# Gated delta attention in 128 pipelined units: helpers cut into single operations, each with waits of its own, and another order on all engines

## The edit

No product of TensorE changes its shape or number. Helpers that held several operations are cut into single ones, each with the waits that it needs: `taps` into nine `tap`, `level_keys` into `keys`, `decayed`, `next_suffix`, `next_prefix`, `masked` into `masked`, `filled`, `turned_first`, `next_w` into `less` and `turned`, `softplus_rest` into two, `decay_sizes` and `decay_logs` into four, `squares` and `guess_squares` into three each, `features` into `roots_of`, `dots_of`, `denominator`, `inverse_denominator`, `cosines`, `cosine_feature`, `lengths`. Some waits are added (`level_product` now waits for `ks` as well, `filled` raises a counter behind its waits). Then all four orders are new:

- VectorE: masked(D,5), errors(B), inverse_out(E), tap(A,KEY,1), tap(A,KEY,2), softplus_kept(C), tap(A,KEY,3), softplus_rest(C), less(D,1), turned(D,1), gated(E), next_suffix(C,0), decayed(C,0), filled(D,5), next_prefix(C,0), keys(C,1), decayed(C,1), less(D,2), next_suffix(C,1), tap(A,VALUE,1), turned(D,2), next_prefix(C,1), keys(C,2), decayed(C,2), next_suffix(C,2), masked(C,0), keys(C,3), next_prefix(C,2), less(D,3), decayed(C,3), next_suffix(C,3), masked(C,1), next_prefix(C,3), keys(C,4), filled(C,0), next_suffix(C,4), turned(D,3), decayed(C,4), keys(C,5), next_prefix(C,4), filled(C,1), less(D,4), tap(A,VALUE,2), turned(D,4), decayed(C,5), tap(A,QUERY,1), tap(A,VALUE,3), tap(A,QUERY,2), masked(C,2), tap(A,QUERY,3), filled(C,2), decay_input(B), less(D,5), masked(C,3), masked(C,4), filled(C,3), turned_first(C), filled(C,4).
- TensorE: projection(A,KEY), value_guess(B), inverse_queries(E), turn_values(C), gate_product(E), product_t(D,1), outputs(E), product_x(D,1), projection(A,VALUE), sums(B), product_t(D,2), turn_sums(B), product_x(D,2), projection(A,QUERY), level_product(C,0), product_t(D,3), level_product(C,1), product_x(D,3), out_projection(E,0), product_t(D,4), level_product(C,2), out_projection(E,1), level_product(C,3), turn_features(B), product_x(D,4), hidden_layer(B), product_t(D,5), level_product(C,4), second_layer(B), level_product(C,5), product_x(D,5), spread(B).
- ScalarE: silu(B) of key and value, squares(B) of key and value, silu(B) of query, log_tables, first_tap(A,KEY), decay_sizes(C), squares(B) of query, inverse_out(E), decay_parts(C), error_squares(B), copy_t(D,1), decay_logs(C), decay_positive(C), guess_squares(B), error_sizes(B), squared(E), gate(E), decays(C), sums_out(B), copy_t(D,2), turned_sums(B), first_tap(A,VALUE), values(C), first_tap(A,QUERY), copy_t(D,3), gate_tables, copy_t(D,4), turned_features(B), hidden(B), scaled(E,0), scaled(E,1), copy_t(D,5), beta_and_amp(B).
- GpSimd: keep_smalls(D), fresh_suffix(D), bring_taps(A), bring_gates(E), decay_scale(C), unit_smalls(C), added(F,0), added(F,1), first_inverse(D), scaled_masks(C), own_product(B), add_positive(C), softplus_sum(C), own_scores(C), roots_of(B), denominator(B), dots_of(B), norm_part(E,0), inverse_denominator(B), norm_part(E,1), cosines(B), cosine_feature(B), bring_decays(B), norm_part(E,2), scaled_queries(D), lengths(B), norm_part(E,3).

The cuts, as the diff has them for the helpers that the prediction speaks of most (the orders are those above):

```diff
-                def level_keys(C, l):
...
+                def keys(C, l):
                     i, s = C.i, 2 ** l
...
                     wait_count(dve, sems["level_ps"], nth(C, LEVELS, l + 1) - LEVELS)
+                    dve.wait_ge(sems["suf_step"], nth(C, LEVELS - 1, l))
+                    nc.vector.tensor_tensor(lower(ks[:, l - 1, :], s), lower(qkv[i][:, KEY, :], s), lower(suf[:, :], s), ALU.mult).then_inc(sems["ks_ready"], 1)
...
+                def next_prefix(C, l):
+                    s = 2 ** l
+                    dve.wait_ge(sems["kq_ready"], nth(C, LEVELS, l + 1))
+                    dve.wait_ge(sems["suf_step"], nth(C, LEVELS - 1, l + 1))
...
+                def filled(C, l):
+                    dve.wait_ge(sems["level_ps"], nth(C, LEVELS, l // 2 * 2 + 2))
...
+                    dve.sem_inc(sems["dve_held"], 1)
...
-                def features(B, E):
+                def roots_of(B):
...
+                    step.settle(2)
...
                     if E:
                         squared(B, E)
+                        gate(E)
                     if C:
                         decays(C)
...
+                    if l > 0:
+                        pe.wait_ge(sems["ks_ready"], nth(u, LEVELS - 1, l))
                     pe.wait_ge(sems["kq_ready"], nth(u, LEVELS, l + 1))
...
```

More of the change, by code:

```diff
@@ L2427, in pool_step @@
                     if C:
+                        decay_scale(C)
+                        unit_smalls(C)
+                    if F:
+                        added(F, 0)
+                        added(F, 1)
+                    if D:
+                        first_inverse(D)
+                    if C:
+                        scaled_masks(C)
+                    if B:
+                        own_product(B)
+                    if C:
                         add_positive(C)
-                    if B:
-                        bring_decays(B)
-                    if C:
                         softplus_sum(C)
                         own_scores(C)
+                    if B:
+                        roots_of(B)
+                        denominator(B)
+                        dots_of(B)
+                    if E:
+                        norm_part(B, E, 0)
+                    if B:
+                        inverse_denominator(B)
+                    if E:
+                        norm_part(B, E, 1)
+                    if B:
+                        cosines(B)
+                        cosine_feature(B)
+                        bring_decays(B)
+                    if E:
+                        norm_part(B, E, 2)
                     if D:
@@ L2436, in pool_step @@
                     if B:
-                        own_product(B)
-                    if C:
-                        unit_smalls(C)
-                        scaled_masks(C)
-                    if B:
-                        features(B, E)
-                    if E and not B:
-                        for k in range(NORMS + 1):
-                            norm_part(B, E, k)
+                        lengths(B)
+                    if E:
+                        norm_part(B, E, 3)
                 run_units(pool, pool_step)
@@ L2525, in level_keys @@
[L2525 to L2536 removed]
+                        dve.wait_ge(sems["pre_step"], nth(C, LEVELS - 1, l))
@@ new lines, in vector_step @@
+                    if C:
+                        next_suffix(C, 1)
+                    if A:
+                        tap(A, VALUE, 2, 1)
+                    if D:
+                        turned(D, 2)
+                    if C:
+                        next_prefix(C, 1)
+                        keys(C, 2)
+                        decayed(C, 2)
+                        next_suffix(C, 2)
+                        masked(C, 0)
+                        keys(C, 3)
+                    if E and not B:
+                        mean_squares(E)
@@ L2631, in vector_step @@
-                    if A:
-                        taps(A, VALUE, 2)
-                        taps(A, QUERY, 3)
+                        turned(D, 3)
+                    if C:
+                        decayed(C, 4)
+                        keys(C, 5)
+                        next_prefix(C, 4)
+                        filled(C, 1)
+                    if D:
+                        less(D, 4)
+                    if A:
+                        tap(A, VALUE, 2, 2)
+                    if D:
+                        turned(D, 4)
```

368 lines of the change are left out of this document (204 added, 164 removed).

## What the kernel has to compute

```python
q, k, v = (short_conv(x @ W.T, conv) for W, conv in ...)     # causal conv of 4 taps, then silu
v_hat = k @ Wsv.T;  e = v_hat - v
s = stack([sqrt(sum(e*e)), sum(abs(e)), 1 - cos(v_hat, v)])  # three features per token and head
beta = sigmoid(mlp_b(s));  amp = mlp_a(s)
g = -exp(A_log) * softplus(k/norm(k) * amp + dt_bias)        # log decay per channel
for t in range(T):                                           # state S of 128 x 128 per head
    S = S * exp(g_t);  S = S + k_t (v_t - k_t S) * b_t;  o_t = q_t S
o = rmsnorm(o) * norm_w * sigmoid(x @ Wg1.T @ Wg2.T + bg2)
x = x + o @ Wo.T
```

## Baseline

| what | value |
|---|---|
| median of 3 runs | 6828.59 us (6823.12 to 6834.34) |
| the profiled execution's own time | 6820.04 us |
| its span, first to last instruction | 6818.1 us |
| busy share of the span | PE 83%, DVE 76%, POOL 51%, ACT 50% |
| mean granted TensorE clock | 0.925 of full speed |

### One profiled run, no edit

One profiled execution on the slowest core, in us unless ns is written; L12 is line 12 of the kernel. 1 busy time (PEld: TensorE's weight loads), 2 busy tenths in 40 slices (PEclk: granted clock), 3 DMA queues, 4 the chain that ended last, 5 costly groups with the idle time before them and its releaser, 6 DMA issues. The chain is left out here.

```text
span 6818.1 us, 198567 instructions
## 1 busy us (share of the span) xinstructions
PE 5675.2 (83%) x67832; PEld 3928.4 (58%) x67833; DVE 5205.6 (76%) x11007; ACT 3437.5 (50%) x7228; POOL 3491.6 (51%) x5415
## 2 busy tenths in 40 slices
PE   5878999888458889898898988989889889688583
PEld 4757888655235555555555555555555555577342
DVE  6966777652358898888888898988988898555564
ACT  2324444312136566666666666666666566476121
POOL 2320000030337777877778787787777777400303
PEclk9989999899779999999999999999999999898697
DMA  1000000112310000000000000000000000001213
GB/s 35 0 17 6 5 5 5 38 41 83 90 29 15 16 13 16 14 16 16 13 16 16 13 16 13 16 16 13 16 13 16 16 13 14 12 13 61 78 63 103
DMA packets 137621, 172.73 MB, mean 25 GB/s; under 512 B 29104, under 2 KB 112144, under 8 KB 136720
## 3 DMA queue, kind: packets, MB, share of 16 engines
q1 hardware_dynamic: 125200, 137.43, 6.6%
q0 software_dynamic: 12288, 33.57, 1.6%
HBM read 128.74 MB, written 42.21 MB: 25 GB/s over the span
## 5 line engine op out<-in xcount | busy, mean ns | idle before, releaser
L2957 PE MATMUL d_ps_tx<-d_W,d_NT 64*64 64x64 f32 x10240 | 458.6, 230 | 260.5 <-DVE d_W L2573 223.7
L1589 POOL MEMSET m_earlier<- 128x64 f32 x2 | 0.3, 152 | 1263.5 <-POOLq L3106 1263.5
L2526 DVE TENSOR_TENSOR d_kq<-d_qkv,d_pre 128x512 f32<-128x512 f32 x768 | 542.7, 707 | 121.0 <-ACT d_pre L2756 121.0
L2957 PEld LDWEIGHTS d_ps_tx<-d_W,d_NT 64*64 64x64 f32 x10240 | 374.9, 140 | 435.6 <-issue 427.2
L2492 DVE SCALAR_TENSOR_TENSOR d_y<-d_ps_kv,d_head,d_y 128x504 f32<-128x504 f32 (+2 forms) x768 | 558.4, 727 | 52.0 <-ACT d_y L2705 33.7
L2967 PEld LDWEIGHTS d_ps_tx<-d_T,d_W 64*64 64x64 f32 x10240 | 350.4, 135 | 374.9 <-issue 372.3
L2697 ACT COPY d_T<-d_ps_tx 128x128 f32<-128x128 f32 x640 | 165.6, 259 | 740.9 <-PE d_ps_tx L2957 740.9
L2877 PE MATMUL d_ps_kv<-d_xnT,d_wqkv 128*128 (+1 forms) x1024 | 504.9, 616 | 16.5 <-DVE d_y L2492 9.0
L2351 POOL TENSOR_TENSOR d_roots<-d_radicand,d_power 128x20 f32<-128x20 f32 x128 | 458.7, 3583 | 10.0
L2967 PE MATMUL d_ps_tx<-d_T,d_W 64*64 64x64 f32 x10240 | 438.3, 225 | 2.2 <-ACT d_T L2697 2.2
L1629 POOL DMA_INDIRECT m_xn<-m_rows_out,m_homes x128 | 121.4, 948 | 595.8 <-DMA m_rows_out<-m_ye 557.4
(11 more groups left out here) (462 smaller groups left out, 15862.9 us busy)
## 6 DMA issues: line engine op xcount, KB each, us to landing
d_wqkv<-in_d_wqkv SPq DMA_DIRECT2D x128, 384.0 KB, 3.1
m_xg<-m_rows_in SPq DMA_DIRECT2D x144, 128.0 KB, 2.0
m_rows_out<-m_ye SPq DMA_DIRECT2D x144, 128.0 KB, 1.7
b_ctx<-in_ctx SPq DMA_DIRECT2D x64, 128.0 KB, 2.0
d_wg<-in_d_wg SPq DMA_DIRECT2D x128, 64.0 KB, 2.6
x_sb<-in_x SPq DMA_DIRECT2D x8, 512.0 KB, 7.4
m_wgu<-in_m_wgu SPq DMA_DIRECT2D x2, 2048.0 KB
out<-x_sb SPq DMA_DIRECT2D x8, 512.0 KB, 3.5
```

The source lines that it names most:

```text
L2526: nc.vector.tensor_tensor(dst, src, by, ALU.mult).then_inc(sems["kq_ready"], 1)
L2957: last = nc.tensor.matmul(ps_t[rows, j * S:(j + 1) * S], NT[rows, l - 1, j, :], lower_first(W[i][rows, 0, j, :], 2 ** l), start=True, stop ...
```

## Timing with the edit

The kernel now needs 1.6% less time.

The changed kernel takes 6718.64 us (median of 4, 6704.63 to 6724.9) against 6830.03 us before on the same chip: ratio 0.9835, 95% interval 0.9817 to 0.9853. It is faster by 111 us where 305 were forecast; the time lies in the range (6350 to 6745). The profiled execution spans 6723.1 us.

What follows compares the result with a forecast made beforehand. No engine was full; a 30.40 us ring through several engines set the pace. The new GpSimd ring summed to 27.9 us: (30.40 - 27.9) x 122 = 305 us gained, so 6524 us, range 6350 to 6745.

Steps and rivals of the forecast that it cites:

- the slower rival: Three TensorE waits each drop the clock, 1.7 us a time: 31.1 us per unit, 6914 us; chance 0.08.
- its clock at 1.00: Sign of being right: TensorE's idle in three pieces below 1 us, its granted clock at full speed.
- TensorE's list: TensorE's work per unit: 27.4 us, less 1.28 and 0.4 of clock cost, 25.7; must fit in the period.
- The ring: Tightest chain through GpSimd and ScalarE, `decay_scale` to next `decay_scale`: 27.75 us, with 0.1 for a table load 27.9.
- 1, unit_smalls: GpSimd's `decay_scale` and `unit_smalls`, seven small operations at 0.2 each plus 0.1 for waits: 1.5 us.
- 2, own_product: GpSimd's tile operations, both `added` through `own_product`, 1.28 each, 1.34 for masks: 6.45 us, sum 7.95.
- 3, softplus_sum: `softplus_rest` behind `own_product`, 0.69 us, hand-overs 0.25, then two GpSimd tile operations of 1.28: sum 11.45.
- 4, statistics at GpSimd: ScalarE's `decays` 0.72 and hand-over 0.1, then `sums_out`, turning, `turned_sums`: 2.4 us, sum 13.85.
- 5, last norm_part: GpSimd from `roots_of` to last `norm_part`, 10.7 before, with `scaled_queries` and `bring_decays` inserted: 11.3 us, sum 25.15.
- 6, next decay_scale: ScalarE's two `scaled` of 0.84, then `copy_t`, beta and amp, and two hand-overs: 2.6 us, sum 27.75.
- the port: GpSimd whole-tile operations blocking VectorE's `suf` updates and key products: some 2.0 us per unit, expected to go.
- the power that blocks nothing: GpSimd's powers under VectorE's level operations cost VectorE nothing; holding the port, 3.58 us, 6597 us, chance 0.02.

Runs made afterwards that it cites:

- experiment 7: Changed kernel, order untouched, plus one useless 384-column TensorE product ahead of `turn_features`: 6557.2 us, ratio 0.9596.
- experiment 6: Four reorderings, mainly on ScalarE, of the changed kernel with `product_x(D,4)` ahead of `turn_features(B)`; the last also drops the gate's tanh: 6665.52, 6691.6, 6601.35, 6566.37 us.
- experiment 3: Gate's tanh made an identity, removing the third table load: 6655.15 us on the changed kernel, 6619.93 us with `product_x(D,4)` also ahead of `turn_features(B)`.
- the swap: Changed kernel with `product_x(D,4)` moved ahead of `turn_features(B)` on TensorE: 6618.1 us, ratio 0.9695.
- experiment 2: Changed kernel with useless products ahead of `turn_features`: two of 512 columns, 6630.85 us; or 24 of 64 by 64, 6755.82 us.
- early_amp: Changed kernel with `product_x(D,4)` ahead of `turn_features(B)`, and on ScalarE `copy_t(D,5)` and `beta_and_amp(B)` ahead of both `scaled(E)`: 6665.52 us, ratio 0.9756.

## Review

### Why the prediction was right and wrong

The forecast was 6524 us, 195 us below what came. The runs divide that: 161 us are the clock (6718.6 less the 6557.2 of experiment 7), and the 33 left are the period at full clock, 28.18 us and not 27.9 (0.28 x 122 = 34). That the time lies in the range is owed to the width of the range and not to the mechanism: the period of 29.60 us is a mixture of 28.16 and 30.24, and the forecast had no such mixture.

**The failed step** is the argument against the slower rival, that "the smaller idle pieces in the 10.1 us left the clock at 1.00", and with it the expectation of "its clock at 1.00". Of the three waits that the rival named, at 0.4 to 0.7 us each, one came in every unit, ahead of `turn_features`, with 0.89 to 1.00 us, and it was enough; the one in `turn_sums` is 0.35 to 0.41 us in 39 units, and the one for the last `copy_t` does not show. The rival's mechanism happened with one fall per unit, not three, in 70 units of 109, at 30.23 - 28.16 = 2.07 us and not 1.7. So the sum put the clock's cost in the new order at nothing, and it came to 70/109 x 2.07 = 1.3 us per unit. One stretch in which the clock stayed up did not show that it stays up: in the kernel before itself 31 of 105 units do not fall at all after the longer wait.

**TensorE's list** was taken at 25.7 us by removing one fall (1.68 us) from the mean unit. Only 74 of 105 units have one, so 1.2 us should have come off: 26.2. Experiment 7 measures 2904.86/3000 x 28.2 less the filler's 0.91, or 26.4. It still fits in 28.2, so this cost nothing.

**The ring** was right in its sum to 0.4 us at full clock, but in part by another path. By the steps, from one `decay_scale` (start 3512.23) in experiment 7, in us:

| end of step | predicted | measured |
|---|---|---|
| 1, unit_smalls | 1.5 | 1.42 |
| 2, own_product | 7.95 | 7.59 |
| 3, softplus_sum | 11.45 | 12.05 |
| 4, statistics at GpSimd | 13.85 | 14.43 |
| 5, last norm_part | 25.15 | 25.87 |
| 6, next decay_scale | 27.75 | 28.18 |

The mis-sized term is step 3. `softplus_rest` was to stand behind `own_product`, with 0.69 us and hand-overs, 0.94 in all; the wait of `add_positive` is 1.70 us, and `softplus_rest` stands not behind `own_product` but behind the softplus' own chain: the exponential on ScalarE, `softplus_kept` and a tap.

```profile
3518.40 0.63 ACT L2846 ACTIVATE d_u<-d_u 128x512 f32<-128x512 f32 x1
3519.07 1.04 DVE L2524 TENSOR_SCALAR d_sumsT<-d_u 128x512 f32<-128x512 f32 x1 [0.54 <-ACT d_u L2846]
3520.03 0.71 DVE L2515 SCALAR_TENSOR_TENSOR d_y<-d_ps_kv,d_head,d_y 128x488 f32<-128x488 f32 x1
3520.66 0.68 DVE L2528 TENSOR_TENSOR d_sumsT<-d_u,d_sumsT 128x512 f32<-128x512 f32 x1
```

From amp (3511.85) to that exponential ScalarE works without a gap that the timeline shows, so it is ScalarE's list that fills the first 7 us there, and GpSimd's tile operations of step 2, done at 7.59, have 1.70 us to spare. That this path sets the pace of 28.18 us is argued from the trace: the steps of any unit add up to its period, and the runs of experiment 6 that shortened pieces of it started from another order on TensorE.

**Right:** the port, with `suf` and key products at 0.41 us and `own_product` at 1.27; the power that blocks nothing; the small operations at 0.2; the third load, one and not two, at the line named; its price on the ring was put at 0.1 us, and experiment 3 measured nothing with the swap and a part of 63 us without it. The exclusion rule in "SBUF — State Buffer" of the Trainium skill, section on who interferes with whom, again does not describe the power: in the changed kernel a key product takes 0.41 us inside its 3.58 us. The waits added by the split were costed at nothing: with the old orders the short units stayed at 29.0 to 29.4 us.

**The baseline** hid a part of it. 30.40 us is a mean of 29.2 and about 30.9. The forecast took the clock's loss off every unit and gave the new order none; both kernels lose it in two units of three. Without the falls the change is worth more than 111 us: 1.06 us per short unit, some 130 us, and 161 between the two kernels with their idle pieces filled (6718 and 6557 us), where the filler leaves the old one's units 0.16 us longer than its short ones.

### What to carry to other kernels

Before a mean period is taken as a ring, list the length of each unit: two lengths mean two regimes, and a change is costed in each. Where TensorE waits about a microsecond once per unit, look at the granted clock behind the wait: here splitting the piece gave 100 us and filling it 161 in the new kernel, and filling it some 115 in the old one, where the whole change gave 111. A filler that outlasts the wait costs time again (28.83 and 29.95 us per unit in experiment 2 for 28.2 in experiment 7). An operation that runs in another's waiting time (`scaled` here) is not free to move behind what is waited for.

### What was not expected of the hardware

A wait of 0.9 us is followed by a stretch of 6.8 us at half the clock in some units and not in others with the same work around it (70 and 39 of 109). "TensorE: Matmul & The Clock Gate" of the Trainium skill, section on a second failure mode, describes a kernel whose TensorE idles briefly between groups of products and whose clock swings between both levels. The trace agrees: 0.50 and 1.00, behind waits of 0.89 to 1.00 us. Length alone does not decide: in `early_amp` TensorE idles 1.03 us ahead of `value_guess`, behind 1.88 us of 512-column products, and 109 of 111 units keep the same 29.0 us, with the clock at 1.00 over the loop:

```profile
2300.00:5300.00 3000.00, 2738.79 (x35246) 1764.73 (x35247) 2448.47 (x5997) 2111.85 (x4346) 2387.39 (x4039) 1.00 0.05 16
```

It is not chance either: in the kernel before, seven long units and three short ones follow each other in the same order nine times over, each length within 0.06 us of the one ten units earlier. What sets this order, and so in which units the clock falls, stays open; no run varied what stands ahead of the wait alone.
